# Rows of zeros above and below a DRAM array, so that every halo load of a depthwise 7x7 convolution has 32 rows

## The chip, the cores and the metric

One core of one Trainium2 chip runs the whole program in one launch. The metric is the device time in microseconds. Median of three runs of the kernel before: 8223.87 us (8220.47 to 8225.1).

## The reference, cut to what matters

The input x has shape (4, 384, 128, 128) in float32: four images, 384 channels, 128 rows, 128 columns. Two layers follow each other, each of them added to its own input.

```python
x = x + _L0_conv_ref(_gn(x), ...)   # group norm, layer norm, 1x1 and 3x3 convolutions, channel attention, layer norm
x = x + _L1_conv_ref(_gn(x), ...)   # the last stage of the kernel
def _L1_conv_ref(x, w_avg, b_avg, w_max, b_max, w_mix, gamma, beta):
    x_w = gelu(mean(x) @ w_avg.T + b_avg + max(x) @ w_max.T + b_max)        # (b, c)
    xr = (x_w[:, :, None] * w_mix[None]).reshape(b, c, 7, 7)
    Gx = sqrt(sum(xr * xr)); Nx = Gx / (mean over channels of Gx + EPS)
    kern = gamma * (xr * Nx) + beta
    return depthwise convolution of x with kern, 7x7, zero padding of 3
```

So the last stage is a 7x7 convolution of every channel of every image with its own kernel, the zero padding included.

## The kernel before, in words

**First layer.** Image by image. `images` (L408) loops over the four of them; in each, sixteen blocks of eight rows pass through normalisation, the 1x1 products on TensorE, the 3x3 convolution on VectorE, GpSimd and ScalarE, and the attention follows. The result, x1, is stored by SP at L538 into a DRAM scratch array `x1_scratch` of the shape (row, channel, image, column) = (128, 384, 4, 128), which is the array between the two layers. Of one row of it, one channel is 4 x 128 numbers, or 2 KB.

**Before the first image**, SP issues twelve loads of 2 MB for the group statistics (L428), waits for them to be used, and loads the first two blocks of image 0 (`load_xin`, L434). The next thing that it issues is the store of a finished block (L448) and then the load of the third block (L467).

**Last stage, its units.** The 384 channels are cut into 24 supergroups of 16 channels, and each supergroup into five units. Unit k < 4 takes four channels (4k to 4k+3 of the supergroup) and all output rows 0 to 103: four windows r = 0 to 3 of 32 input rows, each of which gives 26 output rows, lie one below the other on the 128 partitions (partitions 32r to 32r+31). A partition holds 4 channels x 4 images x 128 columns, 8 KB. The fifth unit takes the remaining output rows 104 to 127 of all sixteen channels, four channels in each quarter of the partitions. There are 120 units.

**Loads of a unit.** `load_window` (L578) issues four DMAs, one for each r, into `xw[:, k]`. The array in DRAM has no padding, so for r = 0 of a unit k < 4 the window begins three rows above the image: the load takes 29 rows and leaves three partitions alone. For the fifth unit it takes 27 rows (LAST_WIN) four times. All other loads take 32. The partitions that are not loaded hold zeros from a memset of the whole of `xw` by GpSimd (L682), for which SP waits once (L590).

**The engines in a unit.** ScalarE (L951, 16 instructions) scales and shifts `xw` into `y`, one of two buffers. GpSimd sums `y` in pairs and fours along the row (L693, L696). VectorE makes sixes and sevens of these (L1563, L1566). TensorE (L1236) makes the 7x7 convolution out of 7 x 16 matmuls of 32 x 26 (the `conv` half of PSUM) and then 32 matmuls that add the residual and the box term (the `rest` half). VectorE multiplies the first by a gain (L1584) and adds the second (L1588); the order in its queue is L1584 and L1588 of unit u, then L1563 and L1566 of unit u+1. ScalarE may begin unit u when the `rest` matmuls of unit u-2 are done.

**Stores of a unit.** The result of one channel and image is 4 x 26 rows of 512 bytes (24 rows in the fifth unit). SP stores twelve of the sixteen (L611), ScalarE's queue the other four (L966).

**The order on SP** in the last stage (`units`, L594): for each unit, wait until its `rest` matmuls are done, load the same unit of the next supergroup (four DMAs), wait until VectorE has finished, and issue twelve stores. Four loads of convolution matrices (`load_toep`, L573, 364 KB each) come once in a supergroup. SP works through this list in order: what stands behind an instruction that cannot go on, waits.

Of the kernel before, what the change touches and what calls it, by code (L numbers as in the profile page):

```python
# [7 lines left out]
F32 = mybir.dt.float32  # L8
# [5 lines left out]
P = 128  # L14
B, C, H, W = 4, 384, 128, 128
# [52 lines left out]
PAD = K7 // 2  # L68
XP = W + 2 * PAD
CG = 4  # L70
WIN_Y = 32
OUT_Y = WIN_Y - K7 + 1
NY = P // WIN_Y
LAST_Y = NY * OUT_Y
LAST_WIN = H - LAST_Y + PAD
SG = CG * NY
NSG = C // SG
UNITS = NY + 1
assert LAST_Y + OUT_Y >= H > LAST_Y
GN_COLS = 4096  # L80
GN_LOADS = HW // GN_COLS

# [5 lines left out]
def build(nc, x, w_qkv, dw_qkv, chans, w_avg, w_max, w_mix_ch,  # L88
# [3 lines left out]
    with ctx:  # L92
        def sb(name, shape):
            return ctx.enter_context(nc.sbuf_tensor(name, shape, F32))

        def sem(name):
            return ctx.enter_context(nc.semaphore(name))

        v_dram = nc.dram_tensor("v_scratch", (B, C, HW), F32, kind="Internal").ap()
        x1_dram = nc.dram_tensor("x1_scratch", (H, C, B, W), F32, kind="Internal").ap()  # L100

        ps = ctx.enter_context(nc.psum_tensor("ps", [P, 8, 512], F32))

# [5 lines left out]
        zrow = sb("zrow", [P, W])  # L109
# [39 lines left out]
        def carve(start, *dims):  # L149
            n = int(np.prod(dims))  # L150
            v = arena[:, start:start + n]
            names = "abcdef"[:len(dims)]
            if len(dims) > 1:
                v = v.rearrange(f"p ({' '.join(names)}) -> p {' '.join(names)}",
                                **{k: d for k, d in zip(names, dims)})
            return v, start + n
# [32 lines left out]
        wraw, _ = carve(o_acc, G, M9 * P)  # L189
        gnx, o = carve(0, 2, GN_COLS)  # L190
        assert o <= o_ubuf
# [34 lines left out]
        xw, o = carve(o, UNITS, CG * B, W)  # L226
        y, o = carve(o, 2, CG * B, XP)
# [13 lines left out]

        par_in = sem("par_in")
        const_set = sem("const_set")
        passed = sem("passed")

        gn_in = [sem(f"gn_in{i}") for i in range(2)]
# [85 lines left out]
        pads_zero = sem("pads_zero")  # L332
# [16 lines left out]
        xr = x.rearrange("b (g p) h w -> b p g (h w)", p=P)  # L349
        xg_n = x.rearrange("b (g p) h w -> (b g) p (h w)", p=P)  # L350
        vr = v_dram.rearrange("b (g p) n -> b p g n", p=P)
        x1r = x1_dram.rearrange("y (g p) b w -> b p g y w", p=P)
        x1y = x1_dram.rearrange("y c b w -> y (c b w)")

        def of_image(ap, b):
            return ap[bass.ds(b, 1)].rearrange("a p g n -> (a p) g n")
# [60 lines left out]
        def _(sp):  # L417
# [5 lines left out]
            with sp.Fori(0, G) as n:  # L423
                for q in range(GN_LOADS):
# [3 lines left out]
                    sp.dma_start(gnx[:, q % 2, :],  # L428
                                 xg_n[bass.ds(n, 1), :, q * GN_COLS:(q + 1) * GN_COLS].rearrange("a p n -> (a p) n")
                                 ).then_inc(gn_in[q % 2], 16)  # L430
            sp.wait_ge(gn_used, G * GN_LOADS + 2)
            sp.wait_ge(wc_ready, 2)
            def load_xin(xb, i):
                sp.dma_start(xin[:, i], xb[:, :, i * PX:(i + 1) * PX]).then_inc(x_in[i], 16)  # L434

            for i in range(2):
                load_xin(of_image(xr, 0), i)

            def image(b, last_image):
                xb, vb = of_image(xr, b), of_image(vr, b)  # L440
# [132 lines left out]
            def load_toep(m, par):  # L573
                for r in range(NY):
                    sp.dma_start(toep[WIN_Y * r:WIN_Y * (r + 1), par].rearrange("p q c k j -> p q (c k j)"),
                                 toep_in[bass.ds(m * NY, NY)].rearrange("q i n -> i q n")).then_inc(toep_in_sem[par], 16)

            def load_window(m, k):  # L578
                for r in range(NY):
                    if k < NY:  # L580
                        lo, n, first = max(0, PAD - OUT_Y * r), WIN_Y, m * SG + CG * k
                        row = OUT_Y * r - PAD + lo
                    else:
                        lo, n, first = 0, LAST_WIN, m * SG + CG * r
                        row = LAST_Y - PAD
                    sp.dma_start(xw[WIN_Y * r + lo:WIN_Y * r + n, k].rearrange("p a w -> p (a w)"), x1y[row:row + n - lo, bass.ds(first * (B * W), CG * B * W)]  # L586
                                 ).then_inc(xw_in[k], 16)

            load_toep(0, 0)
            sp.wait_ge(pads_zero, 1)  # L590
            for k in range(UNITS):
                load_window(0, k)

            def units(m, par, half, last):  # L594
                if not last:

                    sp.wait_ge(rest_done, m * UNITS + 2)
                    sp.sem_inc(passed, 1)
                    load_toep(m + 1, 1 - par)
                for k in range(UNITS):  # L600
                    if not last:

                        sp.wait_ge(rest_done, m * UNITS + (k + 3))
                        sp.sem_inc(passed, 1)
                        load_window(m + 1, k)
                    sp.wait_ge(summed, m * UNITS + (k + 2))
                    sp.sem_inc(passed, 1)
                    for c in range(CG - 1):
                        for b in range(B):
                            dst, src = result_rows(m, k, c, b)  # L610
                            sp.dma_start(dst, src).then_inc(og_stored[k], 16)  # L611
# [7 lines left out]
        def _(pool):  # L619
            nc.gpsimd.memset(ones[:], 1.0).then_inc(const_set, 1)  # L620
            nc.gpsimd.memset(mean_c[:], 1.0 / C).then_inc(const_set, 1)
            nc.gpsimd.memset(zrow[:], 0.0)
            nc.gpsimd.memset(zero1[:], 0.0).then_inc(const_set, 1)
            nc.gpsimd.memset(eps_gn[:], EPS_GN).then_inc(const_set, 1)

# [53 lines left out]
            images(pool, image)  # L679

            pool.wait_ge(batch_done, B)
            nc.gpsimd.memset(xw, 0.0).then_inc(pads_zero, 1)  # L682
            nc.gpsimd.memset(y, 0.0).then_inc(pads_zero, 1)

            def units(m, par, half, last):
# [16 lines left out]
        def _(act):  # L702
# [226 lines left out]
            for t in range(3 * G):  # L929
                act.wait_ge(chb_ready, t + 1)  # L930
                v, g = t // G, t % G
# [1 line left out]
                  ).then_inc(chb_set, 1)  # L933

            act.wait_ge(tables_ready, 1)
            act.wait_ge(pads_zero, 2)

            def units(m, par, half, last):
                for k in range(UNITS):
# [330 lines left out]
        def _(dve):  # L1270
# [29 lines left out]
            with dve.Fori(0, G) as g:  # L1300
                for q in range(GN_LOADS):
                    dve.wait_ge(gn_in[q % 2], g * (8 * GN_LOADS) + 16 * (q // 2 + 1))
                    dve.sem_inc(passed, 1)
                    for t in range(GN_COLS // 512):
                        ins = V.bn_stats(gnb[:, bass.ds(g, 1), q * (GN_COLS // 512) + t, :].rearrange("p a s -> p (a s)"),
                                         gnx[:, q % 2, 512 * t:512 * (t + 1)])
# [357 lines left out]
```

## Time and profile before

| | |
|---|---|
| median of three runs | 8223.87 us |
| the profiled execution, its own time | 8229.14 us |
| its span | 8227.2 us |
| VectorE busy | 7103.3 us, 86% |
| TensorE busy | 6936.2 us, 84% |
| GpSimd busy | 4909.6 us, 60% |
| ScalarE busy | 4897.2 us, 60% |
| bytes read and written in HBM | 562.74 MB, 301.99 MB |

The span is what lies between the first and the last instruction of the profiled execution; 1.94 us lie around it. The shares are means over the span: the first layer takes about 6370 us and the last stage the rest, and the two have different limits, so the last stage has to be read by itself. A busy time of TensorE's matmuls is modelled, and a GpSimd time is rough. "PEclk" is the granted TensorE clock as a share of 2.4 GHz. "DMA share" is the mean busy share of the core's 16 DMA engines. In the queue of SP, the duration of a DMA instruction is the time that issuing it took, not that of the transfer; several in a row are shown as one line with their count.

### The profile page before, as it was taken

Reading aid. Unit: us, or ns where it says so; the run is one execution under the profiler, and the core shown is the slowest. Engines: PE = TensorE matmul, PEld = TensorE weight load, DVE = VectorE, ACT = ScalarE, POOL = GpSimd, SP = SyncE. Lnnn points to the kernel's source line nnn. Section 1 sums busy time; section 2 is a strip of 40 time slices with the busy share of each in tenths; the row PEclk is TensorE's granted clock in tenths of the full one; section 3 lists DMA queues with packets and bytes.
Section 4 is the critical chain, followed back from the end, with each engine's and each line's share of the span. In section 5 each row is a group of like instructions: output and inputs, shape, how many; then the busy total and the mean of one; then the engine's idle time right before and its main releaser. Section 6 shows DMA issues by size and latency. Waiting matters only on the chain.

```text
span 8227.2 us, 175082 instructions
## 1 busy us (share of the span) xinstructions
PE 6936.2 (84%) x61474; PEld 3754.7 (46%) x61474; DVE 7103.3 (86%) x6148; ACT 4897.2 (60%) x7937; POOL 4909.6 (60%) x1788
## 2 busy tenths in 40 slices
PE   4989897979989897998997979998988777777777
PEld 2555454445555444455554445555544443333433
DVE  5999997979999987999997979999968677677776
ACT  2777774457777743777775447777743444444433
POOL 3888881058888700888883038888800555555545
PEclk7999998989999998999998989999989888888888
DMA  4111105911111187111112931111056555555555
GB/s 164 46 39 46 44 39 171 301 68 47 42 43 46 43 266 227 42 46 46 39 46 96 311 127 44 47 44 40 37 167 207 136 144 148 140 144 148 142 144 136
DMA packets 658331, 874.35 MB, mean 106 GB/s; under 512 B 48944, under 2 KB 444208, under 8 KB 641328
## 3 DMA queue, kind: packets, MB, share of 16 engines
q1 hardware_dynamic: 602288, 839.73, 32.5%
q10 hardware_dynamic: 55296, 25.19, 1.2%
q8 instruction: 404, 6.62, 0.3%
q14 instruction: 343, 2.81, 0.1%
HBM read 562.74 MB, written 301.99 MB: 105 GB/s over the span
## 4 chain that ended last, share of the span: by engine, by line
issue 47%; DVE 20%; SPq 16%; PE 11%; ACT 2%; POOL 2%; DMA 1%; DVEq 1%; ACTq 0%; POOLq 0%
SPq L611 13%; DVE ps L1355 13%; PE ps L1031 4%; PE ps L1157 3%; SPq L586 3%; DVE arena L1355 2%; PE ps L1044 1%; PE ps L1051 1%; DVE arena L1474 1%; DVE var L1331 1%; DMA arena<-x_scratch 1%; DVE arena L1480 1%; ACT ps L771 1%; DVE arena L1487 1%; POOL arena L662 1%
## 5 line engine op out<-in xcount | busy, mean ns | idle before, releaser
L1355 DVE SCALAR_TENSOR_TENSOR ps<-arena,dw,ps 128x1024 f32<-128x1024 f32 (+1 forms) x3136 | 3803.0, 1275 | 208.3 <-ACT ps L771 191.6
L1031 PE MATMUL ps<-arena 128*128 128x512 f32 x6912 | 3179.5, 601 | 68.7 <-ACT arena L760 54.7
L662 POOL TENSOR_TENSOR arena<-arena 128x1024 f32<-128x1024 f32 (+1 forms) x1024 | 2405.4, 2349 | 633.8 <-ACT arena L782 576.9
L1031 PEld LDWEIGHTS ps<-arena 128*128 128x128 f32 x6912 | 1262.2, 193 | 1332.4 <-issue 1224.1
L1236 PE MATMUL ps<-arena 32*26 32x512 f32 x34560 | 1362.0, 672 | 445.4 <-DVE arena L1566 283.3
L951 ACT ACTIVATE arena<-arena 128x128 f32<-128x128 f32 x1920 | 753.0, 482 | 1027.6 <-DMA arena<-x_scratch 924.7
L633 POOL TENSOR_TENSOR arena<-arena 128x1536 f32<-128x1536 f32 x128 | 440.4, 3442 | 1390.9 <-ACT arena L741 1390.9
L1236 PEld LDWEIGHTS ps<-arena 32*26 32x26 f32 x34560 | 702.3, 103 | 1105.1 <-issue 900.7
L1157 PE MATMUL ps<-arena 128*128 128x512 f32 x2304 | 1052.3, 603 | 5.5 <-ACT arena L893 5.5
L760 ACT ACTIVATE arena<-ps,bias_u 128x512 f32<-128x512 f32 x1152 | 780.5, 678 | 358.3 <-PE ps L1031 357.9
L782 ACT ACTIVATE arena<-arena,dw 128x1024 f32<-128x1024 f32 (+1 forms) x768 | 872.4, 1136 | 158.4 <-POOL arena L662 158.1
L693 POOL TENSOR_TENSOR arena<-arena 128x2143 f32<-128x2143 f32 x120 | 468.6, 3905 | 821.2 <-ACT arena L951 821.2
L1044 PE MATMUL ps<-ident,arena 128*128 128x128 f32 x3048 | 484.0, 283 | 325.2 <-ACT arena L808 218.0
L771 ACT ACTIVATE ps<-arena,dw 128x1024 f32<-128x1024 f32 (+1 forms) x448 | 498.1, 1112 | 426.3 <-DVE arena L1355 426.3
L656 POOL TENSOR_SCALAR arena<-arena,dw 128x1024 f32<-128x1024 f32 (+1 forms) x256 | 722.8, 2823 | 14.0 <-POOL arena L662 14.0
L1044 PEld LDWEIGHTS ps<-ident,arena 128*128 128x128 f32 x3048 | 376.0, 144 | 749.2 <-issue 315.0
L1563 DVE TENSOR_TENSOR arena<-arena 128x2139 f32<-128x2139 f32 x120 | 358.1, 2984 | 333.6 <-POOL arena L696 333.6
L1157 PEld LDWEIGHTS ps<-arena 128*128 128x128 f32 x2304 | 422.8, 192 | 470.5 <-issue 469.1
L1355 DVE SCALAR_TENSOR_TENSOR arena<-arena,dw,ps 128x1024 f32<-128x1024 f32 (+1 forms) x448 | 567.4, 1266 | 0.4
L1051 PE MATMUL ps<-arena 128*128 128x144 f32 (+1 forms) x3072 | 540.4, 316 | 13.0 <-ACT arena L808 10.6
L696 POOL TENSOR_TENSOR arena<-arena 128x2141 f32<-128x2141 f32 x120 | 502.1, 4184 | 21.4 <-POOL arena L693 21.4
L1051 PEld LDWEIGHTS ps<-arena 128*128 128x128 f32 x3072 | 483.3, 203 | 47.1 <-ACT arena L808 30.0
(142 smaller groups left out, 6593.5 us busy)
## 6 DMA issues: line engine op xcount, KB each, us to landing
arena<-in_x SPq DMA_DIRECT2D x224, 768.0 KB, 5.7
arena<-in_x SPq DMA_DIRECT2D x64, 1536.0 KB, 6.3
arena<-v_scratch SPq DMA_DIRECT2D x128, 768.0 KB, 6.6
x_scratch<-arena SPq DMA_DIRECT2D x384, 256.0 KB, 3.3
v_scratch<-arena SPq DMA_DIRECT2D x180, 512.0 KB, 2.6
arena<-x_scratch SPq DMA_DIRECT2D x288, 256.0 KB
out<-arena SPq DMA_DIRECT2D x1152, 52.0 KB
arena<-in_toep SPq DMA_DIRECT2D x96, 364.0 KB, 6.4
```

What stands on the lines that cost most here:

```text
L611: sp.dma_start(dst, src).then_inc(og_stored[k], 16)
L656: nc.gpsimd.tensor_scalar(part, ubuf[:, m, r0 + dy:r1 + dy, dx:dx + W], dw[:, m, 3 * dy + dx:3 * dy + dx + 1], None, ALU.mult).then_inc(po ...
L662: nc.gpsimd.tensor_tensor(acc, acc, part, ALU.add).then_inc(pool_step, 1)
L760: A(ubuf[:, m, 2 + ROWS_T * j:2 + ROWS_T * (j + 1), 1:W + 1], ps[:, 4 + t % 2, :].rearrange("p (r w) -> p r w", w=W), ACT.Identity, bias=b ...
L782: A(prod[:, z % 2, r0 * W:r1 * W].rearrange("p (r w) -> p r w", w=W), ubuf[:, m, r0 + dy:r1 + dy, dx:dx + W], ACT.Copy, scale=dw[:, m, 3 * ...
L951: ins = A(y[:, s, B * c + b, PAD:PAD + W], xw[:, k, B * c + b, :], ACT.Identity, bias=bias, scale=scale)
L1031: ins = mm(ps[:, 4 + t % 2, :], wc[:, k, P * m:P * (m + 1)], xin[:, odd, k, TILE * j:TILE * (j + 1)], start=(k == 0), stop=(k == G - 1))
L1044: ins = pe.transpose(ps[:, 6, P * (x - xs[0]):P * (x - xs[0] + 1)], accs[:, odd, 2 * g + q, W * r:W * (r + 1)], ident[:])
L1051: ins = mm(ps[:, 7, WOFF[a]:WOFF[a] + hi - lo], qT[:, 0, P * a:P * (a + 1)], qT[:, 1, lo:hi], start=(start and a == 0), stop=stop, skip_gr ...
L1157: ins = mm(ps[:, s + a, :], at[:, k, P * a:P * (a + 1)], vin[:, j, k], start=(k == 0), stop=(k == G - 1))
L1236: ins = mm(ps[WIN_Y * c:WIN_Y * c + OUT_Y, bank + r, :].rearrange("p (b w) -> p b w", b=B), weights(r, c), moving(r, c), start=start, stop ...
L1355: V.scalar_tensor_tensor(out=dst if last else acc, in0=ubuf[:, m, r0 + dy:r1 + dy, dx:dx + W], scalar=dw[:, m, 3 * dy + dx:3 * dy + dx + 1 ...
```

## The change

The scratch array gets 136 rows (PADDED = 104 + 32): three rows of zeros above the image and five below. `x1r`, through which the first layer stores, is a view of the rows 3 to 130. SP writes the eight rows of zeros itself, right after the first two blocks of image 0 are loaded: eight DMAs of 768 KB, whose source is the 128 x 128 tile of zeros `zrow`, read twelve times for each partition (1,536 runs of 512 bytes in each). A semaphore `zrow_set` lets them begin and `x1_padded` counts them. In the last stage, every load of a window now has 32 rows of 8 KB, 20 of 20 in a supergroup instead of 12 of 20. The memset of `xw` on GpSimd is gone, with SP's wait for it; in its place SP waits for the eight rows. ScalarE's wait for GpSimd's memsets counts one instead of two. The added partitions of the first window hold zeros, as they did; those of the fifth unit's windows hold image rows or zeros.

```diff
+PADDED = LAST_Y + WIN_Y
-        x1_dram = nc.dram_tensor("x1_scratch", (H, C, B, W), F32, kind="Internal").ap()
+        x1_dram = nc.dram_tensor("x1_scratch", (PADDED, C, B, W), F32, kind="Internal").ap()
+        zrow_set = sem("zrow_set")
+        x1_padded = sem("x1_padded")
-        x1r = x1_dram.rearrange("y (g p) b w -> b p g y w", p=P)
+        x1r = x1_dram[PAD:PAD + H].rearrange("y (g p) b w -> b p g y w", p=P)
...
             for i in range(2):
                 load_xin(of_image(xr, 0), i)
+            sp.wait_ge(zrow_set, 1)
+            for row in [*range(PAD), *range(PAD + H, PADDED)]:
+                sp.dma_start(x1_dram[row].rearrange("(p q) b w -> p (q b) w", p=P),
+                             zrow[:].unsqueeze(1).broadcast_to([P, C * B // P, W])).then_inc(x1_padded, 16)
...
             def load_window(m, k):
                 for r in range(NY):
-                    if k < NY:
-                        lo, n, first = max(0, PAD - OUT_Y * r), WIN_Y, m * SG + CG * k
-                        row = OUT_Y * r - PAD + lo
-                    else:
-                        lo, n, first = 0, LAST_WIN, m * SG + CG * r
-                        row = LAST_Y - PAD
-                    sp.dma_start(xw[WIN_Y * r + lo:WIN_Y * r + n, k].rearrange("p a w -> p (a w)"), x1y[row:row + n - lo, bass.ds(first * (B * W), CG * B * W)]
+                    row, first = (OUT_Y * r, m * SG + CG * k) if k < NY else (LAST_Y, m * SG + CG * r)
+                    sp.dma_start(xw[WIN_Y * r:WIN_Y * (r + 1), k].rearrange("p a w -> p (a w)"), x1y[row:row + WIN_Y, bass.ds(first * (B * W), CG * B * W)]
                                  ).then_inc(xw_in[k], 16)
             load_toep(0, 0)
-            sp.wait_ge(pads_zero, 1)
+            sp.wait_ge(x1_padded, 16 * (PADDED - H))
...
-            nc.gpsimd.memset(zrow[:], 0.0)
+            nc.gpsimd.memset(zrow[:], 0.0).then_inc(zrow_set, 1)
...
             pool.wait_ge(batch_done, B)
-            nc.gpsimd.memset(xw, 0.0).then_inc(pads_zero, 1)
             nc.gpsimd.memset(y, 0.0).then_inc(pads_zero, 1)
...
             act.wait_ge(tables_ready, 1)
-            act.wait_ge(pads_zero, 2)
+            act.wait_ge(pads_zero, 1)
```

## Rows read from the trace of the kernel before

**Rows 1.** Busy time by stretch of the last stage (x counts instructions):

```profile
core 0: us, PE busy (x) PEld busy (x) DVE busy (x) ACT busy (x) POOL busy (x), PEclk, DMA share, GB/s
6447.00:6598.00 151.00, 127.27 (x3392) 69.36 (x3360) 119.87 (x50) 73.11 (x187) 104.61 (x23) 0.92 0.53 139
...
7506.00:7657.00 151.00, 111.57 (x2896) 57.38 (x2880) 108.57 (x43) 62.73 (x161) 78.97 (x21) 0.84 0.56 144
```

**Rows 2.** Waits of ScalarE, 6640 to 8200 us: total, times, longest, in us:

```profile
ACT arena L951 <- DMA arena<-x_scratch: 895.3, 91, 20.4
```

**Rows 3.** SP's queue in the last stage: start, us, queue, line, operation, count:

```profile
7499.81 5.91 SPq L611 DMA_DIRECT2D out<-arena  x12
...
7511.56 1.75 SPq L586 DMA_DIRECT2D arena<-x_scratch  x4
7513.58 17.18 SPq L611 DMA_DIRECT2D out<-arena  x12
```

**Rows 4.** Chain that ended last, 6000 to 8227 us: start, us, what:

```profile
7106.97 14.07 DMA arena<-x_scratch
```

**Rows 5.** DMA, 40 equal slices of 7524 to 7527 us, then packets:

```profile
GB/s 0 0 109 0 0 0 109 0 0 0 109 0 0 0 0 109 0 0 0 109 0 0 0 109 0 0 0 109 0 0 0 109 0 0 0 109 0 0 0 109
DMA packets 10, 0.08 MB, mean 27 GB/s; under 512 B 0, under 2 KB 0, under 8 KB 0
```

**Rows 6.** DMA of two supergroups, 6900 to 7051 us: packets, queue, issues by size:

```profile
DMA packets 21081, 21.75 MB, mean 144 GB/s; under 512 B 2610, under 2 KB 18805, under 8 KB 19829
...
q10 hardware_dynamic: 4608, 2.10, 5.4%
...
arena<-in_toep SPq DMA_DIRECT2D x8, 364.0 KB, 7.0
arena<-x_scratch SPq DMA_DIRECT2D x8, 232.0 KB
arena<-x_scratch SPq DMA_DIRECT2D x8, 216.0 KB
```

**Rows 7.** Busy time of a start-up stretch, columns as in rows 1:

```profile
80.00:100.00 20.00, 0.00 (x0) 0.00 (x0) 15.24 (x26) 0.00 (x0) 0.00 (x0) 0.50 0.89 341
```

**Rows 8.** GpSimd around 7513 us: start, us, engine, line, shapes:

```profile
7513.27 3.76 POOL L693 TENSOR_TENSOR arena<-arena 128x2143 f32<-128x2143 f32 x1
7517.20 5.68 POOL L696 TENSOR_TENSOR arena<-arena 128x2141 f32<-128x2141 f32 x1 [0.18 <-POOL arena L693]
```

**Rows 9.** VectorE in the same stretch:

```profile
7513.46 5.81 DVE L1563 TENSOR_TENSOR arena<-arena 128x2139 f32<-128x2139 f32 x1 [5.52 <-POOL arena L696]
7519.41 5.71 DVE L1566 TENSOR_TENSOR arena<-arena 128x2138 f32<-128x2138 f32 x1
```

**Rows 10.** VectorE, first units of the last stage:

```profile
6442.22 2.28 DVE L1584 TENSOR_TENSOR arena<-ps,arena 128x2048 f32<-128x2048 f32 x1
...
6450.12 2.39 DVE L1566 TENSOR_TENSOR arena<-arena 128x2138 f32<-128x2138 f32 x1
...
6465.04 2.29 DVE L1584 TENSOR_TENSOR arena<-ps,arena 128x2048 f32<-128x2048 f32 x1
...
6530.46 2.29 DVE L1584 TENSOR_TENSOR arena<-ps,arena 128x2048 f32<-128x2048 f32 x1 [1.43 <-PE ps L1236]
...
6555.52 2.29 DVE L1584 TENSOR_TENSOR arena<-ps,arena 128x2048 f32<-128x2048 f32 x1 [0.68 <-PE ps L1236]
```

**Rows 11.** VectorE, first pass over the last unit:

```profile
8215.43 2.29 DVE L1584 TENSOR_TENSOR arena<-ps,arena 128x2048 f32<-128x2048 f32 x1 [2.10 <-PE ps L1236]
```

**Rows 12.** TensorE at its lower clock, one run without a gap:

```profile
7525.27 13.16 PE L1236 MATMUL ps<-arena 32*26 32x512 f32 x320 [10.97 <-DVE arena L1566]
```

**Rows 13.** SP's queue at the start of the first image:

```profile
109.64 0.92 SPq L434 DMA_DIRECT2D arena<-in_x  x2
180.62 0.38 SPq L448 DMA_DIRECT2D v_scratch<-arena  x1
```

**Rows 14.** ScalarE, its first unit of the last stage:

```profile
6416.36 12.44 ACT L951 ACTIVATE arena<-arena 128x128 f32<-128x128 f32 x32 [5.82 <-DVE arena L1550]
```

## The prediction, made before the changed kernel ran

> **What bounds the kernel now.** I read the last stage alone, because the change touches little else. The busy times by stretch come first [rows 1]. Two stretches of equal length do different amounts of work: 3,392 matmul records in the first 151 us, 2,896 in a later 151 us, with TensorE busy 127 us in the one and 112 in the other. A unit has 288 records (7 x 16 and 32 matmuls, two records each), so the stage starts at 12.8 us per unit and then falls to 15.0. No engine is full in the later stretch; TensorE is at 74%, VectorE at 72%. Something that had a lead at the start runs out of it.
>
> The waits name it: between 6640 and 8200 us, ScalarE waits 895.3 us in 91 pieces for loads of a window [rows 2]. The queue of SP shows why loads come late: twelve stores take 5.91 us to issue when nothing holds them, and 17.18 us a unit later [rows 3]. SP stands in the middle of its stores, and the loads stand behind them. The chain has a load that takes 14.07 us from issue to landing [rows 4], for at most 256 KB.
>
> What holds SP? In 3 us inside that long run of stores, the DMA view shows ten packets, none under 8 KB, one every 0.30 us and never two at once: 27 GB/s [rows 5]. That is one DMA engine working alone, on window rows (only they are 8 KB), while fifteen idle and a store cannot be issued. Of the loads, eight in two supergroups have 232 KB, or 29 rows, eight have 27 rows [rows 6]. **My reading:** a load of 29 rows goes to one engine as a whole, that engine is full, and SP stands still when it can take no more.
>
> The sum for that engine fits. Sixteen engines at share 0.89 moved 341 GB/s [rows 7], so one moves 23.9 GB/s, and an 8 KB packet costs 0.342 us (0.30 alone, above). In a supergroup it has 4 x 29 = 116 packets and an even part of the other 492, some 31: 147 packets, 44 to 50 us. ScalarE's store queue has 4,608 packets in 5.4% of 16 x 151 us [rows 6], 28.3 ns for 512 bytes; 8,192 store packets per supergroup, spread evenly, are 512 each, 14.5 us. The matrices, 4 x 364 KB [rows 6] over sixteen, take 3.9 us. Together 62 to 69 us of the 75.5 us that five units take, by far the fullest engine.
>
> On how many engines share a transfer, the Trainium skill ("DMA: Bandwidth & Descriptors", Queues, rings and completion order) states a divisor rule: the largest number up to 16 that divides the outermost size, so 1 for 29 rows, 9 for 27, 16 for 32, and 13 for the stores' 26. By it the engine has 152 window packets and 640 store packets, and the sum would be 68 to 74 us.
>
> **The loads, after.** All have 32 rows. If they spread evenly, each engine has 640/16 = 40 packets per supergroup, 13.7 us instead of 44 to 50; with stores and matrices 32 us. Were the stores on eight engines only, it would be 47 us. Both are below the 62 us that the engines need (next part), so the loads leave the path, and so do SP's stalls: SP needs 5.91 + 1.75 us for twelve stores and four loads [rows 3], and some 0.4 us for its part of the matrices, 8.1 us per unit. The 5% more bytes (32 packets per supergroup, 0.7 us per engine) lie in the same slack.
>
> A rule that speaks against this is on the same page of the Trainium skill (Anatomy of one DMA): a transfer takes about 2.0 us plus its bytes at 436 GB/s, whatever its rows. By it a load of 232 KB lands in 2.5 us, was never the cause, and the change is worth nothing; the trace has 14.07 us, and the page fits its rule to transfers issued by GpSimd, which these are not.
>
> **What is late next: GpSimd and VectorE.** A unit needs two sums on GpSimd and two on VectorE, all from SBUF to SBUF. They exclude each other. GpSimd's first runs 7513.27 to 7517.03, 3.76 us; VectorE's begins at 7513.46 and takes 5.81 instead of 2.39. It ends at 7519.27, 2.24 us after GpSimd let go; GpSimd's second takes 5.68, 1.92 too long, and VectorE's second, 5.71, ends 2.24 us after that [rows 8 to 10]. So a unit needs 3.76 + 3.76 + 2.39 + 2.39 = 12.30 us of what the two share (VectorE's second is the 2.39 of rows 10; its first is as long). That is a floor. TensorE lies under it: 320 records in 13.16 us at its slower pace, 41.1 ns each [rows 12], 11.84 us per unit.
>
> The trace has a stretch that was run without late loads, the first ten units, whose windows lay ready or nearly. Between VectorE's L1584 of unit 0 (6442.22) and of unit 9 (6555.52) lie nine units in 113.30 us, **12.59 us** each; the worst five in it (6465.04 to 6530.46) took 13.08 each [rows 10]. I take 12.59, with 12.30 and 13.08 as ends.
>
> From unit 9 to unit 119 (8215.43 [rows 11]) lie 110 units in 1659.91 us, 15.09 each. At 12.59 they take 1384.9: **275.0 us less**. At 12.30 it is 307 less, at 13.08 221 less. The last unit's tail and the first ten units stay.
>
> **The rows of zeros at the start.** Eight stores of 1,536 runs of 512 bytes, 12,288 packets: at 28.3 ns over sixteen engines 21.7 us. No row shows such a store. From below it costs nothing (it removes nothing, so no gain), from above 21.7 us. It stands on SP behind the loads of 109.64, and SP issues nothing more until 180.62 [rows 13]: 70 us of room, in which no engine waits for a DMA of SP. I take 0. The packets before it in the queues are those loads, which are therefore not delayed. The wait for `zrow` is over when SP comes to it (GpSimd sets it at the program's start), that for the eight rows some 6,000 us before it is asked for.
>
> **GpSimd's memset and the waits.** ScalarE's first unit begins at 6416.36, released by VectorE's table work (L1550), not by a load or a memset [rows 14]. So the memset's end and SP's earlier start at the windows bring 0; if VectorE were earlier, they would bring a few us.
>
> **The sum.** -275 on the profiled execution's 8229.14 us gives 7954; the median lies 5.3 us lower, so the forecast is **7949 us**. By the divisor rule of the skill the sum is the same, as the fullest engine would have 36 us of work in 62.
>
> **Rivals.**
> 1. *The DMA engines still hold SP in part.* The stores of 26 rows stay as they are, and 512-byte packets are most of the count. The whole DMA work of a unit is 0.56 x 16 x 15.09 = 135 us of engine time [rows 1]; even over sixteen that is 8.4 us, over ten 13.5. If the stores and loads fall on about ten engines, a unit takes 13.5 us: 175 us less, 8049. For it: SP's stalls all lie in stores. Against it: in the stall no store packet moved [rows 5]. Chance 0.10.
> 2. *The change does not do what it says*: 29 or 32 rows make no difference to the number of engines, and a window goes to one engine in any case. Then twelve loads of 32 rows would have been on it before too, 20 x 30 packets or some 200 us per supergroup, which 75.5 us exclude. Or SP's stalls come from the stores alone. Time 8224 or a few us more. Chance 0.04.
> 3. *Slower: the rows of zeros hold up image 0.* Their source is one tile read twelve times; if all packets go through one engine, they take 12,288 x 28.3 ns = 348 us, SP's next store (180.62) waits until 459, and the block loads behind it, and with them the image, come 278 us late. It decides only if the eight stores last longer than 291 us, 70 of room and 221 of gain, so on one engine alone (two would mean 104 us of delay). With the gain at its lower end, 221, the time is 57 us longer, 8281. Against it: the destination is one piece without gaps, and block loads of the same 128 partitions use all engines [rows 7]. Chance 0.02.
>
> **How the numbers follow.** My forecast, the floor shared by GpSimd and VectorE, has 0.82; a gain beyond the floor 0.02. A measurement of this kernel can tell about 0.2%, 16 us. Faster: 0.82 + 0.10 + 0.02 = 0.94; same 0.04; slower 0.02. The range is the forecast's own: from 12.30 us per unit, 8224 - 307 = 7917, to 13.08 with the zeros fully on the path, 8224 - 221 + 22 = 8025. It leaves out the three rivals and the little beyond the floor, 0.18.
>
> **What would show it.** Right: ScalarE's wait for window loads nearly gone; SP issuing twelve stores in about 6 us throughout; L1584 every 12.3 to 13.1 us; VectorE's and GpSimd's sums longer on average, since they now meet in most units; a TensorE clock nearer to the first stretch's 0.92 than to 0.84; in the first image, no later block. Wrong: SP still standing in its stores, with a DMA share that shows a few engines at work (rival 1); the unit time at 15 us (rival 2); the second store of SP after 200 us (rival 3); or a unit time well above 13.1 us with no late load, which would mean that the first ten units were no fair sample.

## The result, and the profile after

The changed kernel takes **8081.5 us** (median of 4 runs, 8075.96 to 8092.16) against 8224.5 before: ratio 0.983, 95% interval 0.9815 to 0.9845. It is 143 us faster, about half of the 275 that were forecast, and its time lies above the range. The profiled execution took 8075.96 us, its span 8074.0.

The busy times by stretch show what came and what did not (columns as in [rows 1]):

```profile
6447.00:6598.00 151.00, 124.71 (x3298) 64.96 (x3279) 116.71 (x47) 69.82 (x178) 103.22 (x23) 0.93 0.69 165
...
7506.00:7657.00 151.00, 118.35 (x3114) 59.02 (x3096) 114.45 (x46) 69.87 (x179) 97.97 (x23) 0.92 0.67 162
```

The first stretch is like the one of before, 3,298 matmul records against 3,392. The later one has 3,114: more than the 2,896 of before, but not the first one's pace, which was forecast to last. TensorE is busy 118 of 151 us at a granted clock of 0.92.

What was to go has gone. ScalarE no longer waits for a window load; all of its waiting is now for TensorE, which has to finish unit u-2 (compare [rows 2]; the waits of ScalarE, 6640 to 8050 us):

```profile
ACT arena L952 <- PE ps L1237: 759.2, 102, 14.6
```

SP issues its twelve stores in 7 us in the median and 8.8 at the most (6640 to 8040 us), no longer in up to 17 (SP's queue; compare [rows 3]):

```profile
7205.83 7.04 SPq L613 DMA_DIRECT2D out<-arena  x12
7213.98 1.88 SPq L588 DMA_DIRECT2D arena<-x_scratch  x4
7216.84 8.55 SPq L613 DMA_DIRECT2D out<-arena  x12
```

All 480 window loads now have 256 KB and land in 4.9 us in the median; one of them took 14.07 before [rows 4]. The rows of zeros land in 7.9 us each (the issues by size, with the time to landing):

```profile
arena<-x_scratch SPq DMA_DIRECT2D x480, 256.0 KB, 4.9
...
x_scratch<-zrow SPq DMA_DIRECT2D x8, 768.0 KB, 7.9
```

SP needs 23.84 us for the eight, and its next store goes out at 181.02, against 180.62 before [rows 13] (SP's queue at the start):

```profile
109.80 0.92 SPq L437 DMA_DIRECT2D arena<-in_x  x2
110.77 23.84 SPq L443 DMA_DIRECT2D x_scratch<-zrow  x8
181.02 0.38 SPq L455 DMA_DIRECT2D v_scratch<-arena  x1
```

The pace of the units, by VectorE's L1585 (the L1584 of [rows 10, 11]), of units 0, 9 and 10:

```profile
6439.01 2.28 DVE L1585 TENSOR_TENSOR arena<-ps,arena 128x2048 f32<-128x2048 f32 x1
...
6552.07 2.29 DVE L1585 TENSOR_TENSOR arena<-ps,arena 128x2048 f32<-128x2048 f32 x1 [0.91 <-PE ps L1237]
...
6570.14 2.29 DVE L1585 TENSOR_TENSOR arena<-ps,arena 128x2048 f32<-128x2048 f32 x1 [3.02 <-PE ps L1237]
```

and of unit 119:

```profile
8062.34 2.29 DVE L1585 TENSOR_TENSOR arena<-ps,arena 128x2048 f32<-128x2048 f32 x1 [2.08 <-PE ps L1237]
```

Units 0 to 9: nine in 113.06 us, 12.56 each, as before (12.59). **Units 9 to 119: 110 in 1510.27 us, 13.73 each.** They took 15.09 before, and 12.59 were forecast. The 1.14 us too many, 110 times, are 125 us, nearly all of what the forecast missed. The first of these intervals stands above: 18.07 us from unit 9 to unit 10.

### The profile page after: what moved, and what is told of

Its sections match the earlier page's. It is cut to its first block, busy times and chain, and to the rows that moved or that the text cites. A ratio compares the mean times of both kernels' runs of the same rounds, so it can differ in the third digit from the quotient of the medians.

```text
span 8074.0 us, 175089 instructions
## 1 busy us (share of the span) xinstructions
PE 6912.7 (86%) x61474; PEld 3716.0 (46%) x61474; DVE 7051.7 (87%) x6148; ACT 4899.2 (61%) x7937; POOL 5010.3 (62%) x1787
## 4 chain that ended last, share of the span: by engine, by line
issue 48%; DVE 23%; PE 21%; POOL 4%; ACT 3%; ACTq 1%; DVEq 1%; DMA 0%; POOLq 0%; SPq 0%
DVE ps L1356 13%; PE ps L1237 10%; PE ps L1032 4%; PE ps L1158 3%; DVE arena L1356 2%; DVE arena L1567 2%; POOL arena L694 2%; POOL arena L697 1%; PE ps L1045 1%; PE ps L1052 1%; DVE arena L1564 1%; ACT arena L952 1%; DVE var L1332 1%; DVE arena L1475 1%; DVE arena L1481 1%
## 5 line engine op out<-in xcount | busy, mean ns | idle before, releaser
L1237 PE MATMUL ps<-arena 32*26 32x512 f32 x34560 | 1345.3, 647 | 312.3 <-issue 207.7
L1237 PEld LDWEIGHTS ps<-arena 32*26 32x26 f32 x34560 | 673.3, 101 | 984.3 <-issue 785.4
L694 POOL TENSOR_TENSOR arena<-arena 128x2143 f32<-128x2143 f32 x120 | 565.7, 4714 | 579.9 <-ACT arena L952 579.9
L1585 DVE TENSOR_TENSOR arena<-ps,arena 128x2048 f32<-128x2048 f32 x120 | 274.8, 2290 | 274.8 <-PE ps L1237 274.4
```

Of the source, the lines that this page charges most:

```text
L694: nc.gpsimd.tensor_tensor(flat[1][:, 0:n - 1], flat[0][:, 0:n - 1], flat[0][:, 1:n], ALU.add).then_inc(pair_ready, 1)
L1237: ins = mm(ps[WIN_Y * c:WIN_Y * c + OUT_Y, bank + r, :].rearrange("p (b w) -> p b w", b=B), weights(r, c), moving(r, c), start=start, stop ...
```

## The experiments

Each kernel was compared with the kernel before on the same chip; the medians of before in the three groups were 8229.9, 8227.3 and 8229.6 us, and 8224.5 beside the changed kernel, so that times of different groups can be compared to some 5 us only. "Units 9 to 119" is read from the start of VectorE's product with the gain, as above.

**First question: was it the row count?** The kernel before, its 29 rows cut into two loads.

```diff
-                    sp.dma_start(xw[WIN_Y * r + lo:WIN_Y * r + n, k]..., x1y[row:row + n - lo, ...]
-                                 ).then_inc(xw_in[k], 16)
+                    cut = lo + 16 if k < NY and r == 0 else n
+                    for i, j in ((lo, cut), (cut, n)):
+                        if i < j:
+                            sp.dma_start(xw[WIN_Y * r + i:WIN_Y * r + j, k]...,
+                                         x1y[row + i - lo:row + j - lo, ...]).then_inc(xw_in[k], 16)
```

> The kernel before, with no rows of zeros, but the load of 29 rows cut into two DMAs of 16 and of 13 rows. If a load of 29 rows is slow because its row count leaves it on one DMA engine, this alone brings the time of the changed kernel, 8080 within 20 us (five more DMAs per supergroup at 0.45 us on SP, which has room), and ScalarE's wait for window loads goes from 895 us to below 50. If instead the missing rows of zeros, the 27-row loads or the extra wait matter, it stays near 8224.

Measured: 8075.9 us, ratio 0.9816 (0.9800 to 0.9832); this ratio and the changed kernel's 0.983 each lie in the other's interval. Units 9 to 119 took 13.65 us each. The loads of 29 rows are now loads of 128 and 104 KB (issues by size, 6900 to 7051 us; the 27-row loads stay as they were):

```profile
arena<-x_scratch SPq DMA_DIRECT2D x8, 128.0 KB
arena<-x_scratch SPq DMA_DIRECT2D x8, 104.0 KB
```

and ScalarE's waiting for loads is gone without a row of zeros (waits of ScalarE, 6640 to 8050 us):

```profile
ACT arena L956 <- PE ps L1241: 758.1, 103, 18.6
```

So the gain is that of not having 29 rows in one load, and of nothing else in the change. This is also what the divisor rule of the Trainium skill ("DMA: Bandwidth & Descriptors", where the section Queues, rings and completion order sends the reader on to Why a DMA increments its semaphore by 16 and not by 1) gives: 1 engine for 29 rows, 16 and 13 for the two parts. For the 29 rows [rows 5] agree, one 8 KB packet at a time; how many engines the two parts had, no run here shows.

**Second: what do the rows of zeros cost?** The kernel before with the eight stores added, into an array that nothing reads.

```diff
+            sp.wait_ge(zrow_set, 1)
+            for row in range(8):
+                sp.dma_start(zeros_dram[row].rearrange("(p q) b w -> p (q b) w", p=P),
+                             zrow[:].unsqueeze(1).broadcast_to([P, C * B // P, W])).then_inc(x1_padded, 16)
```

> The kernel before, with the eight stores of zeros added at the place that they have in the changed kernel, into a DRAM array that nothing reads; the loads stay as they were. If the stores are hidden in the 70 us in which SP issues nothing, the time stays at 8224 within 5 us. If they cost something, it is up to 24 us more.

Measured: 8232.5 us, ratio 1.0004 (0.9994 to 1.0013). They are hidden.

**Third: the turn of TensorE's loop.** The intervals between units have a pattern of ten in the changed kernel: from unit 9 on, the 11 in which TensorE's loop turns take 18.96 us in the mean, the other 99 take 13.15. TensorE's own rows at the first turn (start, us, records, and in brackets the idle time before):

```profile
6550.85 2.77 PE L1237 MATMUL ps<-arena 32*26 32x512 f32 x67 [0.51 <-issue]
6557.46 1.66 PE L1237 MATMUL ps<-arena 32*26 32x512 f32 x21 [3.84 <-issue]
6560.79 10.71 PE L1237 MATMUL ps<-arena 32*26 32x512 f32 x267 [1.68 <-issue]
```

The last 67 records of unit 9 end at 6553.62. Then come a gap of 3.84 us, 21 records of the next unit, a second gap of 1.68, and the other 267. The second gap lies in the middle of a run of matmuls that waits for no semaphore. The trace of before has the same two gaps at the same place, between the same counts of records:

```profile
6561.08 1.97 PE L1236 MATMUL ps<-arena 32*26 32x512 f32 x21 [3.63 <-issue]
6565.83 11.35 PE L1236 MATMUL ps<-arena 32*26 32x512 f32 x267 [2.78 <-issue]
```

The experiment writes TensorE's loop out:

```diff
-            supergroups(pe, units)
+            for m in range(NSG):
+                units(m, m % 2, m // 2, m == NSG - 1)
```

> The changed kernel, with TensorE's loop over the last stage written out in full: 24 supergroups one after the other instead of 12 passes of a loop body of two. The other engines keep their loops. In the changed kernel VectorE's L1585 comes every 13.74 us on average after the first ten units; the interval in which TensorE's loop turns has 19.05, the other nine 13.15. Theory 1 (the turn of TensorE's loop costs the time that the prediction missed, because the ten units that it took as its sample end just before the first turn): the intervals of 19 us go to about 13, twelve turns x some 6 us are 70 us, and as the pipeline no longer has to refill, the other intervals come down to 12.6: 8081 - 70 to - 130 us, that is 7950 to 8010. Theory 2 (TensorE waits all the time for its instructions, because their DMA packets queue behind the window loads and stores): the turn goes, the rest stays at 13.15: about 8010. Theory 3 (the sums of GpSimd and VectorE exclude each other and cost more than the sample showed): no change, 8081, other intervals get longer as the 19 us one gets shorter.

Measured: 8010.7 us, ratio 0.9730 (0.9714 to 0.9747), 71 us less than the changed kernel; units 9 to 119 take 13.12 us each. TensorE's gaps put down to issue fall (waits of TensorE from 6640 to 7840 us: total, times, longest), of the changed kernel

```profile
PE ps L1237 <- issue: 164.2, 137, 5.0
PE ps L1237 <- DVE arena L1567: 55.1, 18, 4.5
```

and with the loop written out

```profile
PE ps L1237 <- issue: 102.3, 107, 4.6
PE ps L1237 <- DVE arena L1568: 85.8, 25, 5.3
```

The turn is gone, and with it 0.61 us per unit; the rest stays above 13. That is the figure of theory 2. Of its reason, instructions that queue behind loads and stores, the next runs test the stores and the sixth question the loads.

**Fourth: the packets of the stores.** Each store of the last stage writes one row only (those of 24 rows too); the other rows of the output are left out.

```diff
+                n = 1
-                dst = out[b, ..., 0:LAST_Y].rearrange("a (r j) w -> (a j) r w", r=NY)
+                dst = out[b, ..., 0:LAST_Y].rearrange("a (r j) w -> (a j) r w", r=NY)[0:1]
```

> The changed kernel, but every store of a result in the last stage writes 1 of its 26 (or 24) rows, so nearly all 512-byte packets are gone and the DMA share of the last stage should fall from 0.67 to below 0.25; the other rows of the output are left out. Theory 2 (the stores' packets delay TensorE's instruction pages): TensorE's gaps put down to issue nearly vanish, also most of the gap at the loop's turn, and units take 12.4 to 12.6 us: 7930 to 7960. Theory 1 (the turn itself costs the time): the turn's interval stays at 18 to 19 us and the whole within 20 us of 8081. Theory 3 (port): no change, 8081.

Measured: 8053.1 us, ratio 0.9783 (0.9767 to 0.9800), 28 us less: more than theory 1 allowed, far less than theory 2 expected. The DMA share fell from 0.68 to 0.47 (6640 to 7840 us), not below 0.25 as was expected, so the DMA engines were still half busy. The same cut, with TensorE's loop written out:

> The kernel with TensorE's loop written out, and stores of 1 row of 26 (24) as in the run with short stores; the other rows of the output are left out. In the changed kernel short stores gave 28 us. If the stores' packets hold up the pages of TensorE's instructions in straight code too, the gaps put down to issue fall from 1.13 to some 0.8 us per unit and the time to 7970 to 7990. If they only lengthened the turn of the loop, nothing changes: 8010.

Measured: 8030.0 us, ratio 0.9758 (0.9742 to 0.9774), 19 us *more* than with whole stores, the two intervals just touching. TensorE's gaps put down to issue (6640 to 7840 us) went from 164.2 to 140.4 us in the first and from 102.3 to 106.1 in the second; the turn of the loop still makes an interval of 18.10 us in the first, against 18.96. TensorE's waiting for VectorE rose from 85.8 to 105.3 us in the second. Fewer packets thus gave 28 us once and took 19 once. Most of the turn and of the gaps in straight code stays without most of the stores' packets; why the two signs differ is open.

**Fifth: who sets the pace of straight code?** With TensorE's loop written out, either GpSimd's second sum is cut to 8 columns (the box sums are mostly left out; their buffer is set to zero once before the stage),

```diff
-  nc.gpsimd.tensor_tensor(flat[2][:, 0:n - 3], flat[1][:, 0:n - 3], flat[1][:, 2:n - 1], ALU.add)
+  nc.gpsimd.tensor_tensor(flat[2][:, 0:8], flat[1][:, 0:8], flat[1][:, 2:10], ALU.add)
```

> The kernel with TensorE's loop written out (8010.7 us, 13.13 us per unit after the first ten), and GpSimd's second sum of a unit cut from 2141 columns to 8, so that GpSimd and VectorE need 3.76 + 0.1 + 2.39 + 2.39 = 8.6 us per unit of what they share instead of 12.3. This leaves out most of the box sums. Theory P (GpSimd and VectorE set the pace: they need 12.3 us and lose 0.8 in meeting): TensorE becomes the bound at its lower pace or below, 11.8 us or less per unit: 7855 or less. Theory T (TensorE sets the pace: per unit 11.09 us of matmuls, 1.13 us of gaps that the profile puts down to issue, 0.95 us of waiting for VectorE's sums): only the waiting goes, 12.2 us per unit, 7900 within 20; the clock may add some.

or four of TensorE's seven taps are left out.

```diff
-                    for kx in range(K7):
+                    for kx in (0, 3, 6):
```

> The kernel with TensorE's loop written out, with three of the seven column taps of the 7x7 convolution (80 matmuls per unit instead of 144; the other four taps are left out), so that TensorE needs some 6 us per unit. Theory P: nothing changes, 8010 within 15, 13.1 us per unit. Theory T: the pace falls to the floor that GpSimd and VectorE share, 12.3 to 12.5 us per unit: 7910 to 7935.

Measured: 7898.8 us, ratio 0.9598 (0.9582 to 0.9614), and 7981.5 us, ratio 0.9700 (0.9684 to 0.9716); units 9 to 119 take 12.28 and 12.84 us. The first is theory T's figure. TensorE then waits for no sum at all: from 6640 to 7840 us its gaps are 153.5 us, all put down to issue. Some 0.35 of the 0.84 us that a unit gains is its clock, granted at 0.96 in this stretch against 0.92 with the whole sum: a matmul record takes 37.2 ns instead of 38.5.

The second is neither's: with 80 of TensorE's 144 matmuls left in a unit, the pace falls by 0.28 us only, not to 12.3. TensorE's granted clock falls to 0.75 in the same stretch, with 46.6 ns per record, so these 12.84 us are not quite free of TensorE. Units take 9.6 and 15.9 us by turns, and the trace nearly repeats itself every two units (VectorE, start and duration):

```profile
7001.58 2.39 DVE L1565 TENSOR_TENSOR arena<-arena 128x2139 f32<-128x2139 f32 x1 [3.07 <-POOL arena L697]
7004.12 5.71 DVE L1568 TENSOR_TENSOR arena<-arena 128x2138 f32<-128x2138 f32 x1
7009.75 2.28 DVE L1586 TENSOR_TENSOR arena<-ps,arena 128x2048 f32<-128x2048 f32 x1
...
7019.33 2.28 DVE L1586 TENSOR_TENSOR arena<-ps,arena 128x2048 f32<-128x2048 f32 x1
...
7035.49 2.28 DVE L1586 TENSOR_TENSOR arena<-ps,arena 128x2048 f32<-128x2048 f32 x1
```

GpSimd in the same piece:

```profile
7002.08 5.50 POOL L694 TENSOR_TENSOR arena<-arena 128x2143 f32<-128x2143 f32 x1 [0.65 <-ACT arena L952]
7007.76 5.68 POOL L697 TENSOR_TENSOR arena<-arena 128x2141 f32<-128x2141 f32 x1 [0.18 <-POOL arena L694]
```

From 7009.75 to 7035.49, two units take 25.74 us (one of them with its table product). VectorE's second sum takes 5.71 and both sums of GpSimd are stretched to 5.50 and 5.68, because each finds the other at work. 2 x 12.30 is 24.6; the rest is the table product and time in which neither runs a sum, because ScalarE may not start unit u+2 before TensorE has closed unit u, which waits for those sums (in this piece ScalarE waits 10.53 us for TensorE, and GpSimd then 5.43 for ScalarE). Of TensorE's waiting, most is for VectorE (6640 to 7840 us):

```profile
PE ps L1237 <- DVE arena L1568: 447.7, 91, 9.5
```

So the floor of 12.30 us is not reached: what the two share, with the ring ScalarE, GpSimd, VectorE, TensorE around it, runs at 12.84 here.

**Sixth: TensorE's gaps in straight code.** With the small sum, TensorE sets the pace, and its gaps show plainly. Nearly every supergroup has a long one:

```profile
6988.56 4.37 PE L1238 MATMUL ps<-arena 32*26 32x512 f32 x118 [0.86 <-issue]
6998.32 8.81 PE L1238 MATMUL ps<-arena 32*26 32x512 f32 x170 [5.40 <-issue]
```

118 records end at 6992.93, the next come 5.40 us later; 118 and 170 are the 288 of one unit, so the gap lies inside its first 224, the 7 x 16 matmuls, where no semaphore is asked. SP has just issued the next supergroup's matrices, four loads of 364 KB, and a window (SP's queue):

```profile
6985.84 1.77 SPq L582 DMA_DIRECT2D arena<-in_toep  x4
6987.95 1.84 SPq L588 DMA_DIRECT2D arena<-x_scratch  x4
```

and the DMA engines are full for ten microseconds (40 slices of 6985 to 7000 us in tenths, and the time to landing):

```profile
DMA  5443586999999999999999999899993997938889
...
arena<-in_toep SPq DMA_DIRECT2D x4, 364.0 KB, 6.1
```

What TensorE waits for stands in the trace as well. Two DMA queues are of the kind `instruction`; by that name they bring the engines their programs. Writing out TensorE's loop, and nothing else, changes the count of one of them (whole trace, the changed kernel and then the one with the loop written out), so q8 is TensorE's:

```profile
q8 instruction: 404, 6.62, 0.4%
q14 instruction: 343, 2.81, 0.1%
...
q8 instruction: 378, 6.19, 0.3%
q14 instruction: 343, 2.81, 0.1%
```

Its packets have 16 KB, a page of instructions each. Around the gap of 5.40 us, q8 has no packet from 6984.9 to 6995.3 us (the first two lines are all queues of that stretch), and one in the 3 us after that:

```profile
q1 hardware_dynamic: 981, 2.00, 90.8%
q14 instruction: 1, 0.01, 0.4%
...
q8 instruction: 1, 0.02, 2.8%
```

By its own times in the trace this page runs from 6995.37 to 6996.72, 11.6 us after the start of the page before it (there are 222 in 1200 us, one in 5.4), and TensorE goes on 1.60 us after its end. So it is throughout: in this kernel, each of the 18 gaps of 2 us or more between 6640 and 7840 us has the end of such a page in it, 1.25 to 1.66 us before TensorE goes on. In the changed kernel it is all 34 of the gaps of 1.5 us or more that are put down to issue, those at the turn of the loop among them.

The experiment issues one of these four loads with each of the units 0 to 3:

```diff
-                    load_toep(m + 1, 1 - par)
                 for k in range(UNITS):
...
                         load_window(m + 1, k)
+                        if k < NY:
+                            load_toep(m + 1, 1 - par, [k])
```

once on the kernel with the loop written out, once on the changed kernel, once on the one with the small sum.

> The kernel with TensorE's loop written out (8010.7 us), with the four loads of convolution matrices, 364 KB each, issued one with each of the units 0 to 3 of a supergroup instead of all four at its beginning. In straight code TensorE still has some 13 gaps of 2.5 to 5.5 us in 1200 us, about one in a supergroup, in the middle of a unit's matmuls, where no semaphore is waited for. Theory B (the burst of 1.46 MB keeps all DMA engines at work for some 10 us, and the page with TensorE's next instructions waits in it): the long gaps go, some 50 to 60 us in all, of which the pace that GpSimd and VectorE allow (12.84 us per unit with three taps) leaves some 20 to 30 us: 7980 to 7992. Theory S (the gaps belong to straight code as such): no change, 8010 within 10.

> The changed kernel, loops kept, with the four loads of convolution matrices issued one with each of the units 0 to 3. Theory B: the long gaps of TensorE in the middle of units go, the turn of its loop stays at 18 to 19 us: 8045 to 8065. Theory S: no change, 8081 within 10.

> The kernel with TensorE's loop written out and GpSimd's second sum cut to 8 columns (7898.8 us, most of the box sums left out), with the loads of convolution matrices issued one with each of the units 0 to 3. Here TensorE alone sets the pace, so its gaps show undamped: its intervals of 15 us, one in a supergroup, should go to about 11.5. Theory B: 24 x some 3.5 us = 84 us less, 7815 to 7840. Theory S: 7899 within 15.

Measured: 7988.6 us, ratio 0.9709 (0.9692 to 0.9725), 22 less than without; 8060.4, ratio 0.9796 (0.9780 to 0.9812), 21 less; 7847.1, ratio 0.9533 (0.9517 to 0.9549), 52 less. The intervals of the first pair overlap a little, those of the other two lie apart. All are on theory B's side, the last short of its figure. With the loop written out, the longest of TensorE's gaps put down to issue falls from 4.6 to 2.8 us (same stretch as above):

```profile
PE ps L1238 <- issue: 100.9, 116, 2.8
PE ps L1238 <- DVE arena L1569: 79.5, 24, 5.3
```

The gaps put down to issue that last 2 us or more fall from 12 of 40.1 us in all to 7 of 16.4, but the total of all of them hardly moves, 102.3 to 100.9. Of the 0.23 us that a unit gains (13.12 to 12.89), some 0.04 lie in these gaps, 0.09 in waiting for VectorE and 0.10 in TensorE's busy time. With the small sum, 12.28 us per unit become 11.80, of which the gaps give 0.2 (153.5 to 140.0 us); the rest is busy time, at a granted clock of 0.99 instead of 0.96. So spreading shortens the late pages, but much of what it gives back comes by ways that these runs do not separate.

Units 9 to 119 take 12.89 us with the loop written out and the matrices spread, near the 12.84 of the kernel with three taps. This version, the changed kernel with TensorE's loop written out and the matrices spread, is the fastest that computes everything: 241 us below the kernel before, 93 below the changed one.

**Seventh: the other engines' loops.** All five loops of the last stage written out (`supergroups` and ScalarE's own loop as plain `for m in range(NSG)`).

> The changed kernel with the loops of all five engines over the last stage written out. If only TensorE's turn costs anything, 8010 within 8 us, as with TensorE's loop alone. If ScalarE's, SP's or VectorE's turns cost too (their loops also turn every ten units, and ScalarE begins a unit late when its turn falls into it), up to 12 turns x 2 us less: 7985 to 8000.

Measured: 8019.4 us, ratio 0.9747 (0.9731 to 0.9763), 9 us more than with TensorE's alone, the intervals overlapping. The other loops cost nothing that these runs can show.

## Why the prediction was wrong

**Right: what bound the kernel before.** One DMA engine held all 29 rows, SP stood behind it, and ScalarE's 895 us of waiting were its doing [rows 2 to 5]. After the change, ScalarE does not wait for a load, and splitting the 29 rows alone gives the same time. The signs that were named for it came: no late loads, and a TensorE clock of 0.92 in the later stretch.

**Right: the costs put at nothing.** The rows of zeros, the memset that went, and the 5% more bytes. The run with the zeros alone shows the first; SP's rows at the start show the store after them 0.4 us later. The split load, which has none of the three, takes the same time as the change, so together they cost nothing that can be seen.

**Right: that GpSimd's and VectorE's sums exclude each other.** It also is what the Trainium skill states ("SBUF — State Buffer", Terms, on the shared port pair: held for the whole instruction, the other blocks), and [rows 8, 9] had it, with 5.81 us for a VectorE sum of 2.39.

**Wrong: the step "I take 12.59, with 12.30 and 13.08 as ends".** It measured 13.73. The sample had no turn of TensorE's loop in it, so the sum put the turn at nothing, and that is the largest of three parts (us per unit, times 110 units):

| | per unit | in all |
|---|---|---|
| the turn of TensorE's loop (13.73 to 13.12, loop written out) | 0.61 | 67 |
| the burst of matrices (13.12 to 12.89, spread as well) | 0.23 | 25 |
| what is left against the sample of nine intervals (12.89 to 12.59) | 0.30 | 33 |

The first is an error of sampling. TensorE's loop body holds two supergroups, ten units, and the sample ran from unit 0 to unit 9: it ended one interval before the loop turned for the first time. The trace of before had that interval, 20.28 us from unit 9 to unit 10, with the gaps of 3.63 and 2.78 us shown above that no load explains; window loads came late there too. The sum took a pace that no pass of the loop has as a whole.

The second is a contention that the prediction had in the wrong place. It priced the DMA engines against data alone (32 of 62 us) and found room. The mean has room; but for ten microseconds in each supergroup there is none, and TensorE's instructions are among what waits then. That the burst costs about 25 us is shown by spreading it; that all of this goes by way of late pages is not, since the total of the gaps hardly fell.

The third is the length of the sample again, as far as the runs show it. Long and short intervals alternate, and nine of them need not hold their share of long ones. The kernel with three taps shows this plainly: 10.14, 15.95, 9.58, 15.94 us and so on from the first interval; its first nine give 12.50 each, its first ten 12.84, which is its pace to the end. With the loop written out and the matrices spread, the first nine give 12.47, the first ten 12.84, and the rest 12.89. With only the loop written out, the first ten give 12.55 against 13.12 later, so that a better start is not excluded there; its cause stays open. The floor of 12.30 counted the four sums as if none ever waited for the ring around them.

"TensorE lies under it" at 11.84 us was also too simple. In the changed kernel it is busy 1058.7 us for 94.2 units between 6640 and 7940 us, 11.24 each; gaps of 1.87 put down to issue and 0.67 of waiting for VectorE make 13.8. Nor was 41.1 ns per record its price at the lower clock: in the run of [rows 12] the granted clock was 0.81 in the mean, 0.50 for the first 4.9 of its 13.16 us and 1.00 after that. With the loop written out (13.12), TensorE and the two engines of the sums set the pace together: the small sum on GpSimd brought 12.28, three taps on TensorE 12.84.

**The rivals.** The first came nearer to the time (8049) by luck, with the wrong mechanism: SP no longer stands still, its longest batch of stores takes 8.8 us. The prediction's last line, "a unit time well above 13.1 us with no late load, which would mean that the first ten units were no fair sample", is what happened.

## What to carry to other kernels

A load whose row count leaves it on one DMA engine, as the 29 rows did, can cost near a tenth of a stage's time (15.09 us per unit here against 13.73); cutting 29 rows into 16 and 13 does as much as padding them to 32, and needs no rows of zeros. When a stretch of the trace is taken as the pace to come, it must hold whole passes of every loop, the turn included, and, where long and short intervals alternate, as many of the one as of the other. A burst of loads can have a price even where the mean DMA share has room: here, spreading it over the units gave 22 us.

## What the runs showed of the hardware

TensorE stops where its program turns back. In a loop body of ten units (2,880 matmul records, and as many weight loads), the turn costs two gaps, 3.84 and 1.68 us at the first, and makes the unit 18.96 us long instead of 13.15; written out, the same code is 71 us faster over 11 turns. It waits for its instructions. At the first turn, the page on q8 starts at 6553.60 us, as the last records of unit 9 end (6553.62), and ends at 6555.28; TensorE goes on 2.18 us later. In the second gap a page ends at 6559.62, and TensorE goes on 1.18 us later.

The Trainium skill ("Runtime: NRT & Kernel Launch", Instruction fetch mechanics) states that instructions are fetched in pages by DMA, and that a taken branch to a place outside the pages at hand stalls until its page is there; the trace agrees, with the times above. It also says that crossing a page is mostly hidden. Here that does not hold while the DMA engines are full: a gap of 5.40 us in straight code, behind four loads of 364 KB, ends 1.60 us after its page does. With the loop written out, spreading these loads takes the gaps of 2 us or more from 40.1 to 16.4 us in 1200 (the shorter ones grow) and gives 22 us in all, or 52 with the small sum, where TensorE alone sets the pace and its clock rises too.
